# An S4D stage with one fp32 phase, dequantising in place, and a planned order of PE's turns

**Trace summary.** The page is one execution under the profiler, slowest core; times in us unless marked ns, Lnnn a source line. Parts: engine busy times, 40 slices in busy tenths (PEclk is TensorE's granted clock), DMA queues, the critical chain, the costliest instruction groups (busy, mean ns, idle before and its releaser), DMA issues.

```text
span 619.3 us, 10399 instructions; the slowest of 8 cores (607.0 to 619.3 us)
## 1 busy us (share of the span) xinstructions
PE 457.3 (74%) x3054; PEld 378.0 (61%) x3054; DVE 450.5 (73%) x817; ACT 182.8 (30%) x366; POOL 274.1 (44%) x375
## 2 busy tenths in 40 slices
PE   0044775888899999876795678788882981898877
PEld 0033663777788888765684556666661861687745
DVE  4978683997648888975698599778758778277741
ACT  0834331344333333431222223234311230222210
POOL 2748274465454554441596355446554670000000
PEclk9986885777888889976999789899986996699989
DMA  6400000176667777661673266656606300000001
GB/s 171 156 0 0 3 3 1 49 239 228 204 143 192 185 188 194 184 170 35 192 235 117 69 226 202 212 180 215 213 25 212 107 0 2 1 1 3 2 9 60
DMA packets 37686, 71.63 MB, mean 116 GB/s; under 512 B 19968, under 2 KB 21248, under 8 KB 37632
## 3 DMA queue, kind: packets, MB, share of 16 engines
q1 hardware_dynamic: 37632, 70.98, 37.8%
HBM read 65.72 MB, written 1.05 MB: 108 GB/s over the span
## 4 chain that ended last, share of the span: by engine, by line
PE 34%; DVE 25%; DVEq 17%; issue 11%; POOL 5%; ACT 4%; DMA 3%; SPq 0%; POOLq 0%; ACTq 0%
PE ps L1400 19%; DVEq L741 8%; PE ps L1695 4%; DVE quant L242 3%; DVE quant L749 3%; DVE mx_weights L490 3%; DVE quant L246 2%; PE ps L1380 2%; DVE quant L228 2%; PE ps L1517 2%; DVEq L989 2%; DVEq L985 1%; DMA quant<-wd 1%; PE ps L1541 1%; PE ps L1592 1%
## 5 line engine op out<-in xcount | busy, mean ns | idle before, releaser
L627 POOL TENSOR_TENSOR quant<-quant 128x1024 f32<-128x1024 f32 (+1 forms) x67 | 123.8, 1848 | 9.9
L1400 PE MATMUL ps<-yT_t,ring 128*128 128x257 f32 x416 | 106.2, 413 | 0.9 <-POOL yT_t L671 0.6
L1400 PEld LDWEIGHTS ps<-yT_t,ring 128*128 128x128 f32 x416 | 84.9, 209 | 14.5 <-issue 1.4
L749 DVE TENSOR_TENSOR quant<-quant,ps 128x1024 bf16<-128x1024 fp8e4 (+1 forms) x67 | 79.2, 1182 | 18.4 <-issue 10.0
L233 POOL TENSOR_SCALAR quant<-quant 128x32 int32<-128x32 int32 (+1 forms) x67 | 22.6, 337 | 142.7 <-DVE quant L228 141.6
L246 DVE TENSOR_REDUCE quant<-quant 128x32 f32<-128x1024 f32 (+1 forms) x67 | 78.5, 1172 | 2.3 <-DMA quant<-wd 1.9
L1400 PE MATMUL ps<-mx_weights,ring 128*128 128x257 f32 x256 | 72.0, 445 | 1.9 <-DVE mx_weights L919 1.0
L1380 PE MATMUL ps<-identb_t,quant 128*128 128x128 bf16 (+1 forms) x392 | 33.7, 231 | 49.5 <-DVE quant L749 26.8
L1380 PEld LDWEIGHTS ps<-identb_t,quant 128*128 128x128 bf16 (+1 forms) x392 | 26.6, 103 | 62.9 <-issue 59.9
L1400 PEld LDWEIGHTS ps<-mx_weights,ring 128*128 128x128 f32 x256 | 56.5, 226 | 12.7 <-issue 2.8
L242 DVE TENSOR_SCALAR quant<-quant 128x1024 fp8e4<-128x1024 f32 (+3 forms) x81 | 59.4, 734 | 2.6 <-POOL quant L627 1.3
(11 more groups left out here) (245 smaller groups left out, 829.0 us busy)
## 6 DMA issues: line engine op xcount, KB each, us to landing
quant<-wgu SPq DMA_DIRECT2D x43, 512.0 KB, 4.1
quant<-wd SPq DMA_DIRECT2D x16, 512.0 KB, 4.8
ring<-v SPq DMA_DIRECT2D x12, 512.0 KB, 5.9
ring<-wv SPq DMA_DIRECT2D x8, 512.0 KB, 11.6
ring<-wq SPq DMA_DIRECT2D x8, 512.0 KB, 4.2
ring<-wk SPq DMA_DIRECT2D x8, 512.0 KB, 4.4
ring<-wo SPq DMA_DIRECT2D x8, 512.0 KB, 4.3
ring<-wl SPq DMA_DIRECT2D x8, 512.0 KB, 6.1
```

Of the source, the lines that this page charges most:

```text
L627: pool.tensor_tensor(x, x, per_group(inverse), ALU.mult).then_inc(sem["q_scaled"], 1)
L749: v.tensor_tensor(by_group(dq[:, old % 2, 0:n]), by_group(q8[:, old % 2, 0:n]), per_group(size_p[:, old % 3, 0:n // MG]), ALU.mult).then_i ...
L1400: last = pe.matmul(unit_bank(kind, m)[0:rows_, 0:T], lhs(k), rhs(k), start=k == ks[0], stop=k == ks[-1])
```

**Timings so far.**

| what | value |
|---|---|
| time, median of 3 runs | 621.79 us (617.6 to 623.78) |
| profiled execution, slowest core | 620.82 us; span in the trace 619.3 us |
| spans of the 8 cores | 607.0 to 619.3 us |
| PE busy | 457.3 us (74%) |
| VectorE (DVE) busy | 450.5 us (73%) |
| ScalarE (ACT) busy | 182.8 us (30%) |
| GpSimd (POOL) busy | 274.1 us (44%) |
| DMA | 71.63 MB, mean 116 GB/s |

**Task.**

```python
dt = exp(log_dt); A = -exp(inv_A_real) + 1j * A_imag
dtA = A * dt[:, None]
Cc = B * C * (exp(dtA) - 1) / A
V = exp(dtA[:, :, None] * arange(1024))            # e^(x l), phase turns l * Im(dtA) / 2 pi
h = 2 * einsum('chn,hnl->chl', Cc, V).real         # S4D kernel: the tokens
h = concat([cls_tok, h], axis=1)
h = h + attention(layernorm(h))                    # Wq, Wk, Wv, Wo, 32 heads
h = h + (silu(gate) * up) @ U2 @ V2 + b2           # low rank, V1, U2, V2
h = h + layernorm(h) @ weight.T + bias
g, u = mx_linear(y, w_gate), mx_linear(y, w_up)    # y = layernorm(h); every weight is quantised
h = h + mx_linear(silu(g) * u, w_down)             # in groups of 32: power-of-two scale, 8-bit value
```

**Patch.** In the S4D stage the phase of a table entry is one fp32 product of the reduced turn, where it was a high and a low product and their difference. The real exponents are 32 ScalarE activations with the factor as scale, where they were a GpSimd product and one activation. The far table is scaled on GpSimd, and the table rows for PE are built by VectorE in both copies at once from PSUM operands, one sequence at a time. GpSimd computes the second factor of chunks 0 to 5; VectorE computes it for 6 and 7 and takes over the column sums, as reductions. Outside that stage, a piece that PE will turn is dequantised straight into its place in the weights and turned in place, and a plan sets at which point PE and ScalarE turn each one: one point later than before, none in attention and the square layer, and the last ten after the fourth LayerNorm, in two PSUM banks.

```diff
-E2_POOL = (0, 1, 3, 5)
+E2_POOL = (0, 1, 2, 3, 4, 5)
...
+
+    if point[0] == "att" or point[0] == "wl":
+        return 0
+    return PIECES if point == ("end",) else {"v": 2, "v2": 3}.get(point[0], 1)
+
+
+def turn_plan():
+
+    plan, waiting, lately = {}, [], []
+    for point in POINTS:
+        count = PIECES if point == ("end",) else min(turns_most(point), len(waiting))
+        if point == ("end",):
+            waiting += lately + [p for p in range(PIECES) if not by_dma(p) and p + ROUND_LAG >= POINTS[point][0]]
+        plan[point] = waiting[:count]
+        waiting = waiting[count:] + lately
+        lately = [p - ROUND_LAG for p in steps_at(*point) if p >= ROUND_LAG and not by_dma(p - ROUND_LAG)]
+    return plan
+
+
+TURNS = turn_plan()
+assert sorted(sum(TURNS.values(), [])) == [p for p in range(PIECES) if not by_dma(p)]
+
+
 def turns_at(*point):
 
...
+    def place(p):
+
+        w, f, m = piece_of(p)
+        if f is None:
+            return [wgu[:, m]]
+        whole, more = divmod(w, P)
+        parts = [wd[:, f:f + whole, P * m:P * m + P]]
+        return parts + [wd[:, f + whole:f + whole + 1, P * m:P * m + more]] if more else parts
 
...
         pool.wait_ge(sem["x_ready"], 1)
-        pool.tensor_tensor(xm, hx[:, 0][:, None, :].to_broadcast((P, NM, NS)), mul[:, :, None].to_broadcast((P, NM, NS)),
-                           ALU.mult).then_inc(sem["xm_done"], 1)
...
+        pool.wait_ge(sem["tab_sin"], 3)
+        pool.tensor_tensor(TAB[:, FAR, 1:3], TAB[:, FAR, 1:3], ev_far[:, :, None, :].to_broadcast((P, 8, 2, NS)), ALU.mult)\
+            .then_inc(sem["far_done"], 1)
         pool.wait_ge(sem["A_ready"], 1)
-        pool.wait_ge(sem["tab_done"], 3)
-        for n, (part, a) in enumerate(((1, 1), (2, 0))):
-            pool.tensor_tensor(TA[:, 2 + n], TAB[:, FAR, part][:, None].to_broadcast((P, NB, KD, NS)),
-                               A[:, a][:, :, None, :].to_broadcast((P, NB, KD, NS)), ALU.mult)\
+        pool.wait_ge(sem["far_done"], 1)
+        for c in range(NB):
+            pool.tensor_tensor(TA[:, 1, c], TAB[:, FAR, 1], A[:, 1, c][:, None, :].to_broadcast((P, KD, NS)), ALU.mult)\
                 .then_inc(sem["cross_done"], 1)
         pool.wait_ge(sem["rows_copied"], 4)
         pool.wait_ge(sem["p2_copied"], 1)
...
-        def sum_blocks(n, h, squares, parts, out):
-
-            pool.wait_ge(sem["sq_done"], n + 1)
-            if n:
-
-                pool.wait_ge(sem["sum0"], 4 * n)
-            pool.tensor_tensor(parts[:, 0], h[:, 0:4], h[:, 4:8], ALU.add).then_inc(sem["sum0"], 1)
-            pool.tensor_tensor(parts[:, 1], squares[:, 0:4], squares[:, 4:8], ALU.add).then_inc(sem["sum0"], 1)
-            pool.wait_ge(sem["sum0"], 4 * n + 2)
-            pool.tensor_tensor(parts[:, :, 0:2], parts[:, :, 0:2], parts[:, :, 2:4], ALU.add).then_inc(sem["sum0"], 1)
-            pool.wait_ge(sem["sum0"], 4 * n + 3)
-            pool.tensor_tensor(out, parts[:, :, 0], parts[:, :, 1], ALU.add).then_inc(sem["sum0"], 1)
-
...
+                    if by_dma(old - 2):
 
                         v.wait_ge(*turned(old - 2))
                     v.tensor_tensor(by_group(dq[:, old % 2, 0:n]), by_group(q8[:, old % 2, 0:n]),
                                     per_group(size_p[:, old % 3, 0:n // MG]), ALU.mult).then_inc(sem["q_done"], 1)
+                elif old >= 0:
+                    at = 0
+                    for out in place(old):
+                        k, width = out.shape[1:]
+                        x, g = q8[:, old % 2, at:at + k * width], size_p[:, old % 3, at // MG:(at + k * width) // MG]
+                        last = v.tensor_tensor(out.rearrange("p k (g e) -> p k g e", e=MG),
+                                               x.rearrange("p (k g e) -> p k g e", k=k, e=MG),
+                                               g.rearrange("p (k g) -> p k g", k=k)[:, :, :, None]
+                                               .to_broadcast((P, k, width // MG, MG)), ALU.mult)
+                        at += k * width
+                    last.then_inc(sem["q_done"], 1)
                 if p < PIECES:
                     scale_of(v, amax, size_p[:, p % 3, 0:w // MG])
...
             v.drain()
 
             def position_phases():
 
...
+                v.tensor_tensor(am, turn_p[:, None, :].to_broadcast((P, 16, NS)), mb[:, part], ALU.mult)
                 v.drain()
-                v.tensor_scalar(wm[:, part], am[:, part], -0.125, ROUND, ALU.add, ALU.add)
-                v.tensor_tensor(lm, hxp[:, 2][:, None, :].to_broadcast((P, 16, NS)), mb[:, part], ALU.mult)
+                v.tensor_scalar(wm, am, -0.25, ROUND, ALU.add, ALU.add)
                 v.drain()
-                v.scalar_tensor_tensor(nx[:, part], wm[:, part], ROUND, am[:, part], ALU.subtract, ALU.subtract)
-                v.drain()
-                v.tensor_tensor(fr[:, part], lm, nx[:, part], ALU.subtract).then_inc(sem["tab_phase"], 1)
+                v.scalar_tensor_tensor(nx[:, part], wm, ROUND, am, ALU.subtract, ALU.subtract)\
+                    .then_inc(sem["tab_phase"], 1)
                 v.drain()
             position_phases()
 
-            def scaled(part, first):
+            def scaled(part, first, size_e):
                 x = TAB[:, part, first:3]
                 shape = (P, part.stop - part.start, 3 - first, NS)
-                v.tensor_tensor(x, x, ev[:, part][:, :, None, :].to_broadcast(shape), ALU.mult)\
...
             v.wait_ge(sem["tab_sin"], 1)
-            scaled(NEAR, 1)
+            scaled(NEAR, 1, ev_near)
             em, e1 = w12[:, 4, 0:NS], w12[:, 5, 0:NS]
             v.wait_ge(sem["tab_sin"], 2)
-            scaled(STEP, 0)
-            scaled(FAR, 1)
+            scaled(STEP, 0, ev_step)
             v.wait_ge(sem["em_step"], EM_STEPS)
...
-                v.tensor_tensor(TA[:, n], TAB[:, FAR, part][:, None].to_broadcast((P, NB, KD, NS)),
...
+            v.wait_ge(sem["far_done"], 1)
+            v.wait_ge(sem["rows_copied"], 4)
+            for c in range(NB):
+                product(TAp, 1, 0, c)
+                product(TA[:, 0, c], 2, 1, c)
+                v.drain()
+                v.tensor_tensor(GH[:, c, :, 0:2], twice(TAp), twice(TA[:, 0, c]), ALU.add).then_inc(sem["G_done"], 1)
+                v.drain()
+                product(TAp, 2, 0, c)
+                v.drain()
+                v.wait_ge(sem["cross_done"], c + 1)
+                v.tensor_tensor(GH[:, c, :, 2:4], twice(TA[:, 1, c]), twice(TAp), ALU.subtract).then_inc(sem["G_done"], 1)
+                v.drain()
 
         s4d_tables()
+
+        def sums(h, squares, out):
+
+            for x, total in ((h, out[0]), (squares, out[1])):
+                last = v.tensor_reduce(total, x, AX.X, ALU.add)
+            last.then_inc(sem["summed"], 1)
+
+        def sum_chunk(c):
+
+            cols = slice(HC * c, HC * c + HC)
+            v.wait_ge(sem["s4d_h"], c + 1)
+            v.wait_ge(sem["sq_done"], c + 2)
+            sums(h_by_sequence[:, :, :, cols].rearrange("p k b w -> p b w k"),
+                 chunk_squares(c).rearrange("p k b w -> p b w k"), [ln_by_sequence[:, n, :, cols] for n in (H_SUM, SQ_SUM)])
 
         for c in range(L // HC):
             if c == 0:
                 s4d_blocks()
...
             if c not in E2_POOL:
                 last = position_factors(v, c, 1)
             last.then_inc(sem["e_ready"], 1)
-            steps("s4d", c)
+            if c == 2:
+                v.wait_ge(sem["cls_in"], 1)
+                v.wait_ge(sem["sq_done"], 1)
+                sums(hT[:, :, CLS], cls_squares[:, :, 0], [ln[:, n, CLS:CLS + 1] for n in (H_SUM, SQ_SUM)])
+            if c >= 3:
+                sum_chunk(c - 3)
+        for c in range(5, 8):
+            sum_chunk(c)
         v.wait_ge(sem["consts_in"], 48)
 
         def layer_norm(n):
...
-        a.wait_ge(sem["xm_done"], 1)
-        a.activation(ev, xm, ACT.Exp).then_inc(sem["ev_done"], 1)
-
-        a.wait_ge(sem["iotas"], 5)
+        a.wait_ge(sem["iotas"], 6)
+        a.activation(warm[:], quarter[:, 0:1], ACT.Exp)
+        a.wait_ge(sem["x_ready"], 1)
+        for n in range(8):
+            a.activation(ev_step[:, n], hx[:, 0], ACT.Exp, scale=16.0 * n)
+        for n in range(8):
+            a.activation(ev_far[:, n], hx[:, 0], ACT.Exp, scale=128.0 * n)
+        for n in range(16):
+            last = a.activation(ev_near[:, n], hx[:, 0], ACT.Exp, scale=float(n))
...
         for half in range(2):
             part = slice(16 * half, 16 * half + 16)
             a.wait_ge(sem["tab_phase"], half + 1)
-            a.activation(size[:, 0, part], fr[:, part], ACT.Abs).then_inc(sem["tab_abs"], 1)
-            a.activation(size[:, 1, part], fr[:, part], ACT.Abs, bias=quarters[:, 0:1]).then_inc(sem["tab_abs"], 1)
-            a.wait_ge(sem["tab_abs"], 2 * half + 2)
-            a.activation(TAB[:, part, 1], size[:, 0, part], ACT.Sin, scale=-TURN, bias=quarter[:, 0:1])
```

(119 more changed lines are left out.)

55 lines of the change are left out of this document (25 added, 30 removed).

**Effect.** Run time went down by 4.9%.

The changed kernel takes 592.8 us (median of 4 runs, 588.02 to 602.13) against 622.78 us for the kernel before (4 runs, 617.6 to 623.87): ratio 0.9509, 95% interval 0.9393 to 0.9624. In some executions of any of these kernels the cores of one die run slower, so ratios and their intervals are taken without those executions, while the times in us are medians of all. The profiled execution took 591.98 us, its slowest core 590.4 us.

The account below looks back on a forecast made before the run. The prediction held that no engine is full and the S4D stage is one serial chain. S4D -14 us, later turns -4 us and 0 to 1 us for the last ten made -17.5 us: 604.5 us, range 597 to 611.

Parts of the forecast that it names:

- The S4D stage: The whole stage: a shorter serial chain to the table rows and cheaper passes, less the chunks' slower pace, -14 us in sum.
- the term for the tables: Ahead of the first small matmul: coefficients 7.5 us earlier, table rows another 7 us, that matmul at about 50 us.
- that for the chunks: S4D chunks at GpSimd's pace, 4.37 us a factor: cadence costs some 3 us, the last sums give 2.5 us back.
- the step that failed: After the S4D stage: turning one point later removes most of PE's and VectorE's waits, but counts only -4 us.
- the forecast's limit: Stages after the S4D stage: VectorE's own passes and drains hold them, so only -4 us was counted.
- the forecast's doubt: Stages with later turns: removed waits give only -4 us, since VectorE's own passes and drains hold those stages.
- The ten turns left to the end: After the last LayerNorm: about 1.02 us each on ScalarE, beside VectorE's quantising of the activations, costing 0 to 1 us.
- The strongest way to no gain: Late turns in series with copies, 20 us where 10 are hidden, and GpSimd at 4.88 us stretching chunks: 622 us.

**Why the forecast had the direction right and the gain too small.**

**The S4D stage: right in its mechanism, 1.3 us too large.** The forecast said 14 us for a shorter chain of tables and cheaper passes, with the first small matmul 14.5 us earlier, at about 50 us. It ran at 50.4 us on the median core (64.1 before), 13.7 us earlier, and the column means started 12.7 us earlier. With this part alone the kernel took 611.5 us against 625.8. The passes that combine table rows fell from 3.38 and 4.88 to 1.23 us once one operand came from PSUM. The Trainium skill's "GPSIMD Engine Reference", section Specifications, says that GpSimd contends with VectorE instructions with two SBUF inputs; by that rule the new form is free of it, and the trace agrees at 1.23 us beside a GpSimd product. Too large were the term for the tables, by 0.8 us, and that for the chunks, by 0.5 us: the forecast had their cadence slower by 3 us and 2.5 us back from the sums, and they grew from 36.2 to 37.2 us. GpSimd's factor took 3.88 us and not 4.37, and the sums kept a wait of 3.2 us.

**After the S4D stage: the step that failed.** The forecast counted only 4 us for the later turning of pieces, on the ground that VectorE's own passes and drains hold those stages. It was about 18: with the turns' part alone the kernel took 608.0 us against 625.8. This is the larger half of the 30 us, and its cause is the order in which PE and ScalarE turn pieces: on the slowest core PE's waits for ScalarE's copies fell from 22.4 to 8.5 us, and its 26.8 us for pieces that VectorE hadn't finished went. With dequantising in place but the turns at their old points the kernel took 609.8 us, no better than the S4D part alone. Three things were missed.

- *The values stage was held by PE, not by VectorE.* On the slowest core of the kernel before it ran from 104.4 to 174.7 us (the table of the page before, with 122 to 184 us, leaves out its start and takes in 9 us of attention). PE was busy for 62.27 of these 70.3 us, VectorE for 54.19 (the line gives the window, its length, the busy time of PE, its weight loads, VectorE, ScalarE and GpSimd, then granted clock, DMA share and GB/s):

```profile
104.40:174.70 70.30, 62.27 (x292) 52.18 (x292) 54.19 (x82) 24.63 (x61) 35.89 (x44) 0.76 0.52 172
```

and PE's waits for pieces were these:

```profile
PE ps L1380 <- ACT mx_weights L1131: 6.1, 3, 2.2
PE ps L1380 <- DVE quant L749: 1.9, 1, 1.9
```

Each of the three waits of the first line is for ScalarE's copy between two turns in one bank. The forecast listed PE's waits for VectorE (26.8 us) and left out those for ScalarE's copies, which the same list of the whole span showed (below). With the third pair taken out the stage took 60.3 us on one core, against 65.4 us with it on a core of nearly equal clock (0.90 and 0.88). In the changed kernel the forecast's limit is near: VectorE is busy for 55.70 of 59.7 us on the slowest core, PE for 49.19, and PE waits 6.2 us for GpSimd ahead of the first scores. So turning one step later brings only 0.8 us more here (59.5 against 60.3 us).
- *A wait of PE was priced once and can cost twice.* PE's timeline of the kernel before, core 5:

```profile
120.32 0.64 PE L1380 MATMUL ps<-identb_t,quant 128*128 128x128 bf16 x8 [3.96 <-DVE quant L749]
120.76 5.38 PE L1400 MATMUL ps<-mx_weights,ring 128*128 128x257 f32 x16
...
126.86 3.70 PE L1400 MATMUL ps<-mx_weights,ring 128*128 128x257 f32 x16
```

The same sixteen instructions take 5.38 us behind the wait and 3.70 us otherwise. The windows of that core (laid out as the line above) show why:

```profile
116.40:120.30 3.90, 0.00 (x0) 0.01 (x1) 3.71 (x6) 1.36 (x6) 2.61 (x4) 1.00 0.11 30
120.80:126.10 5.30, 5.30 (x21) 4.34 (x19) 5.11 (x7) 1.02 (x1) 3.41 (x4) 0.68 0.77 265
126.90:130.50 3.60, 3.60 (x20) 3.10 (x18) 3.35 (x6) 2.15 (x6) 2.25 (x4) 1.00 0.66 167
```

PE did nothing for 3.9 us; then the granted clock was 0.68 over the unit, between its two levels (1.2 and 2.4 GHz, 0.5 and 1.00), and 1.00 in the next. The Trainium skill's "TensorE: Matmul & The Clock Gate", Part 1, says that the gate follows how busy PE has been recently; the trace agrees, at 1.7 us for this wait. In the changed kernel the values stage had a granted clock of 0.93 on every core, where it was 0.75 to 0.88. Fewer waits aren't the whole of it: with the turns' part alone the same plan ran at 0.78 on two cores, and the stage took 62.6 us there.

- *One long wait was not followed to its cause.* The waits of the kernel before, whole span:

```profile
PE ps L1380 <- ACT mx_weights L1134: 10.9, 3, 9.5
PE ps L1380 <- ACT mx_weights L1131: 10.9, 5, 3.5
```

The 9.5 us is the single wait in the square layer, for a copy that stood behind two squares. The bank was wanted at once because two pieces are turned at that step. With only ScalarE's copies moved ahead of its squares the wait fell to 5.6 to 6.0 us and the layer from 52.5 to 46.7 us. The plan removes the wait differently, since it turns no two pieces at one step there, and it doesn't need to keep the layer free of turns: with its turns put back one step late, one at a step, the layer took 46.9 us. The output layer's 3.0 us are of the same kind: its one pair made PE wait 3.46 us (core 0 of the kernel before), and the changed kernel has none there.

**The delay itself gave about what the forecast had for the whole.** The forecast's 4 us were for turning one point later. With the plan kept but every piece turned at the step right behind its dequantising, the low-rank FFN took 117.8 us instead of 114.2 and the values stage 60.3 instead of 59.5. (Its output layer took 49.6 us instead of 45.5, but with two pairs of turns, and a wait of 1.7 us in each.) In that FFN of core 0, before:

```profile
PE ps L1380 <- DVE quant L749: 20.5, 17, 6.4
```

and changed:

```profile
PE ps L1468 <- DMA ring<-v: 8.2, 4, 4.5
PE ps L1468 <- DVE pz L1072: 6.3, 1, 6.3
DVE work L1079 <- ACT work L1371: 4.4, 1, 4.4
```

A wait of 20.5 us went, and PE then waited 8.2 us for the next weights, 6.3 us for VectorE ahead of the FFN's first product, and VectorE for ScalarE. On the slowest core the wait for weights was 15.5 us and that FFN took 119.5 us, no less than the 118.3 of the median core before. Here the forecast's doubt was right, though what holds the stage is the weights' arrival too, and not only VectorE's passes. It may also be why the time without the delay (ratio 0.9502) can't be told from that of the whole change (0.9509): the delay helps the median core (577.8 against 586.2 us in the profiled executions), hardly the slowest (587.2 against 589.7 us, to PE's last instruction), and the time is that of the slowest.

**The ten turns left to the end cost 2.7 us, not 0 to 1.** They were priced at ScalarE's 1.02 us a copy, 10 us beside VectorE's quantising. They ran from 486.11 to 498.27 us, 12.2 us, since PE and ScalarE still waited for each other by 0.2 to 0.7 us at most hand-overs. The first quantised rows were ready at about 496.6 us (half of 2.36 us behind 495.45), and PE turned them 2.1 us later:

```profile
495.45 2.36 DVE L1117 TENSOR_TENSOR quant<-quant 128x1024 bf16<-128x1024 fp8e4 x2
...
498.73 1.54 PE L1707 MATMUL ps<-identb_t,quant 128*128 128x128 bf16 x13 [1.42 <-ACT mx_weights L1191]
```

With seven of the ten put back into the square layer this stretch took 21.4 us instead of 24.4.

**The strongest way to no gain did not come about.** It had GpSimd slowed to 4.88 us a factor by VectorE, though that figure is of a VectorE pass, and the late turns in series with their copies. A factor took 3.88 us, and the late turns stuck out by 2.7 us, not by 10.

**What to carry to other kernels.**

List PE's waits by every engine that releases them, and ask of each long one what stood ahead of the releasing instruction in its own engine's program: one change of order there cut the 9.5 us to some 6 and the layer by 5.8. A helper's work on PE that shares one bank with the next piece is cheap singly and dear in pairs: 2 us of waiting a pair, or 9.5 where the copy stands behind other work. Price a wait of PE in a PE-held stage with the slower unit that may follow, here 2 to 4 us of wait and at some places 1.6 or 1.7 us on top. Before crediting an edit, compare the granted clock of each stage: 2.4 us between two runs' output layers were cores at 0.72 to 0.74, and not the edit. And removing a buffer wait brings nothing by itself (609.8 us with it gone, 611.5 with it there) as long as the order of work still makes the engines meet.

**What the runs showed of the hardware.**

- The granted clock fell only after the wait was over (core 5 of the kernel before): it was 1.00 in the 3.9 us in which PE did nothing, and 0.68 in the 5.3 us of work behind.
- A wait of 2.15 us was followed by a slow unit at some places (5.31 us at 134.23 us, in the run without the delay) and not at others: in the changed kernel's core 0 the units behind such waits, at 121.31 and 132.91 us, took 3.69 and 3.70 us.
- VectorE's reduction over the eight blocks took 0.57 to 0.63 us for 256 values a row with the reduced axis strided, against 1.21 us for 1,024 values in the groups' maxima: twice the time per value. Whether the stride or the start of each instruction makes it was not tried.
- There are long stretches between full and half clock. In the output layer of the run with dequantising in place and the old points, core 4 had a granted clock of 0.81 from 284.4 to 312.6 us, and each unit of sixteen instructions took 4.46 us; core 0 of the same execution had 1.00 from 287.6 to 311.0 us, and 3.70 us a unit.
